# Three more transposes by DMA in a retention and feed-forward layer

**Profiler page.** The page is one execution under the profiler, slowest core; times in us unless marked ns, Lnnn a source line. Parts: engine busy times, 40 slices in busy tenths (PEclk is TensorE's granted clock), DMA queues, the critical chain, the costliest instruction groups (busy, mean ns, idle before and its releaser), DMA issues.

```text
span 1092.4 us, 20094 instructions; the slowest of 8 cores (1089.1 to 1092.4 us)
## 1 busy us (share of the span) xinstructions
PE 1054.8 (97%) x5923; PEld 550.0 (50%) x6031; DVE 738.0 (68%) x1834; ACT 403.9 (37%) x736; POOL 176.9 (16%) x267
## 2 busy tenths in 40 slices
PE   4999999999999999999999999999999999999994
PEld 3455555455444455455444455455544454455772
DVE  3346777666667776666667776666767776667685
ACT  2364433333333333333332333333332333336782
POOL 5011111110111111110111111110111111111240
PEclk9999999999999999999999999999999999999897
DMA  9999445344555543344455443433445443339588
GB/s 193 188 186 169 100 119 118 77 84 98 97 107 107 106 88 91 78 88 94 97 106 108 107 89 93 87 77 96 92 107 107 106 95 90 78 93 323 165 331 286
DMA packets 171816, 134.37 MB, mean 123 GB/s; under 512 B 146110, under 2 KB 146238, under 8 KB 169664
## 3 DMA queue, kind: packets, MB, share of 16 engines
q1 hardware_dynamic: 167904, 112.49, 42.6%
q0 software_dynamic: 3376, 20.46, 10.4%
q10 hardware_dynamic: 432, 0.14, 0.0%
HBM read 82.98 MB, written 31.46 MB: 105 GB/s over the span
## 4 chain that ended last, share of the span: by engine, by line
PE 93%; DMA 3%; DVE 1%; issue 1%; POOL 0%; ACT 0%; DVEq 0%; POOLq 0%; ACTq 0%
PE PA L537 59%; PE PA L554 19%; PE PO L634 3%; PE PO L648 2%; PE PO L637 2%; DMA w_sb<-wqkvg 2%; PE PS L621 1%; PE PT L608 1%; PE PT L582 1%; PE PA L874 1%; PE PA L852 1%; PE PO L874 1%; PE PA L571 1%; PE PS L852 1%; PE PO L804 0%
## 5 line engine op out<-in xcount | busy, mean ns | idle before, releaser
L537 PE MATMUL PA<-w_sb,zT 128*128 128x512 bf16 x2804 | 663.3, 379 | 6.7 <-ACT zT L1307 2.7
L537 PEld LDWEIGHTS PA<-w_sb,zT 128*128 128x128 bf16 x2880 | 278.7, 98 | 283.1 <-issue 3.0
L554 PE MATMUL PA<-wp_sb,aog 128*128 128x512 bf16 x939 | 210.7, 379 | 1.1
L1347 ACT ACTIVATE v_sb<-PA,dneg 128x256 bf16<-128x256 f32 x124 | 58.9, 475 | 325.7 <-PE PA L537 324.8
L1043 DVE TENSOR_TENSOR sT<-PS,mask 128x512 bf16<-128x512 f32 x64 | 44.2, 691 | 161.5 <-PE PS L621 161.4
L554 PEld LDWEIGHTS PA<-wp_sb,aog 128*128 128x128 bf16 x960 | 93.8, 98 | 106.8
L1354 ACT ACTIVATE gate<-PA 128x512 bf16<-128x512 f32 x124 | 74.0, 597 | 141.5 <-PE PA L537 141.4
L971 DVE BATCH_NORM_STATS2 gst<-aog 128x6 f32<-128x256 bf16 x120 | 51.0, 425 | 79.6 <-ACT aog L1365 79.6
L1036 DVE SCALAR_TENSOR_TENSOR U<-U,dc,PO 128x256 bf16<-128x256 bf16 x240 | 99.5, 475 | 2.5 <-PE PO L648 2.2
L1365 ACT ACTIVATE aog<-PO 128x512 bf16<-128x512 f32 x120 | 70.9, 592 | 0.6 <-PE PO L637 0.6
L986 DVE TENSOR_SCALAR aog<-aog,gmv,grs 128x256 bf16<-128x256 bf16 x240 | 64.1, 342 | 1.5 <-POOL grs L421 1.5
(11 more groups left out here) (266 smaller groups left out, 1005.7 us busy)
## 6 DMA issues: line engine op xcount, KB each, us to landing
x<-x SPq DMA_DIRECT2D x29, 512.0 KB, 4.3
xp<-x SPq DMA_DIRECT2D x28, 512.0 KB, 3.3
w_sb<-wqkvg POOLq DMA_DIRECT2D x12, 1024.0 KB, 40.4
w_sb<-xp SPq DMA_DIRECT2D x24, 512.0 KB, 12.2
out<-w_sb SPq DMA_DIRECT2D x24, 512.0 KB, 4.4
tabq<-tabs SPq DMA_DIRECT2D x29, 256.0 KB, 3.8
tabk<-tabs SPq DMA_DIRECT2D x29, 256.0 KB, 3.6
wp_sb<-wproj POOLq DMA_DIRECT2D x4, 1024.0 KB, 17.8
```

The lines of the kernel that those rows point to most:

```text
L537: mm = E.matmul(PA[n % 3][:], zT_of(t)[:, k * 128:(k + 1) * 128], w_sb[:, nb, k, :], start=(k == 0), stop=(k == KF - 1))
L554: mm = E.matmul(PA[n % 3][:], g, wp_sb[:, vt, h * 512:(h + 1) * 512], start=(vt == 0), stop=(vt == 15))
L1347: E.activation(v_of(t)[:, h * 256:(h + 1) * 256], PA[n % 3][:, 0:256], AF.Copy, scale=dneg[:, h:h + 1])
```

**Timings so far.**

- time, median of 3 runs: 1093.46 us (1092.28 to 1094.72)
- the profiled execution: 1093.99 us, span 1092.4 us on its slowest core
- TensorE busy: 1054.8 us, 97%
- VectorE, ScalarE busy: 738.0 us (68%), 403.9 us (37%)
- granted TensorE clock, mean: 0.991 on that core
- chain that ended last: PE 93%, DMA 3%, VectorE 1%
- transposes by DMA, issue to landing: median 3.1 us (gated outputs, 54), 3.8 us (z, 27)
- issue of one transpose on SyncE: 1.23 to 1.45 us
- reloads of x into weight tiles: 24, 512 KB each, landing 2.7 to 15.2 us after issue

**Task.**

```python
z = layernorm(x)                                   # 4096 x 1024
q, k, v = split(z @ W_qkv)                         # 1024, 1024, 2048 columns
q, k = rotary(q), rotary(k)
out = ((q @ k.T) * decay_mask) @ v                 # causal, per head
normed = groupnorm(out)                            # per head
x = x + (silu(z @ W_g) * normed) @ W_proj
zf = layernorm(layernorm(x))                       # feed-forward input
e = argmax(softmax(bn(mean_over_time(zf)) @ Wr + br))   # one expert for the row
x = x + gate * (relu(zf @ W_down[e] + b_down[e]) @ W_up[e] + b_up[e])
```

**Patch.** Normalised tile 4 and the gated outputs of tiles 2 and 30 are no longer transposed by TensorE and copied by ScalarE. SyncE's queue transposes them, where the loop does so for the tiles between. The counts that others wait for follow the constants.

```diff
-PZ, PQK, PG = 5, 4, (0, 1, 2, NT - 2, NT - 1)
+PZ, PQK, PG = 4, 4, (0, 1, NT - 1)
...
-             ("g0", 0), ("g1", 0), ("z", 4), ("q", 3), ("k", 3), ("g0", 1), ("g1", 1),
-             ("g0", 2), ("g1", 2)]
-    order += [("q", NT - 1), ("k", NT - 1), ("g0", NT - 2), ("g1", NT - 2), ("g0", NT - 1), ("g1", NT - 1)]
+             ("g0", 0), ("g1", 0), ("q", 3), ("k", 3), ("g0", 1), ("g1", 1)]
+    order += [("q", NT - 1), ("k", NT - 1), ("g0", NT - 1), ("g1", NT - 1)]
...
-        return [("ggT0", 16 * (t - 2)), ("ggT1", 16 * (t - 2))]
+        return [("ggT0", 16 * (t - 1)), ("ggT1", 16 * (t - 1))]
...
             state(2, 0)
-            tz(4)
             block_qkvg(3, 9)
...
             block_proj(1, 1)
-            tg(2, 0)
-            tg(2, 1)
...
             state(i - 1, 3)
-            tg(i - 1, 0)
-            tg(i - 1, 1)
             scores(i, 1)
...
-            ev_zT(4)
...
-            ev_g(2, 0)
-            ev_g(2, 1)
...
-            ev_g(i - 1, 0)
-            ev_g(i - 1, 1)
```

**Estimate beforehand.** It took TensorE, busy 97% of the span, as the limit nearly everywhere. The last tile's work 4.6 us later, plus 1 us for the clock, less 0.4 us for tile 4, gave about +5 us: 1098.5 us, range 1095.3 to 1103.0.

**Outcome.** Run time went up by 1.2%.

| | before | after |
|---|---|---|
| time, median of 4 runs each, same chip | 1092.87 us | 1106.09 us |
| ratio, 95% interval | | 1.0121 (1.0108 to 1.0133) |
| the profiled execution, span of its slowest core | 1093.99 us, 1092.4 us | 1107.07 us, 1105.5 us |
| granted TensorE clock, core 2 | 0.991 | 0.988 |
| reloads of x into weight tiles: first issue | 975.86 us | 991.68 us |

The change makes the kernel 13.2 us slower. Where some runs of a kernel had one die slow at a lower clock, its ratio and interval leave them out, while its median may hold them, which moves it by less than 0.4 us.

The account below looks back on a forecast made before the run.

Parts of the forecast that it names:

- main cause: SyncE's queue before the end: the 24 reloads of x stand behind tile 30's transposes and start near 991, 15 us late.
- The eight transposes of tile 4: TensorE: tile 4 keeps its gain of 0.4 us, its transfer issued near 111 us and wanted near 138 us.
- Tile 2: Near 139 to 144 us: late transposes stall TensorE's third output pair by about 1 us, giving the gain back: net nothing.
- Tile 30's sixteen transposes: TensorE, at tile 30's place: sixteen transposes fewer save 0.9 us.
- Tile 8's reload: Lands near 1007 us, nine tiles taking 14 us at 332 GB/s; last group norm near 1008, what follows 4.6 us later.
- The clock: TensorE after idling some 6 us before its last transposes and projection: 1 us added for a lower clock.
- The prediction's other outcome: Tile 8's reload still lands before 1002 us, reloads running well above 332 GB/s; only the saving stays, 1091.5 us.

**Why the prediction was wrong: the right main cause, too small a size.**

The prediction was 1098.5 us, range 1095.3 to 1103.0; the kernel took 1106.09 us against 1092.87. The direction and the main cause were right. The main cause of the loss: SyncE works in program order, and tile 30's second transpose waits for a gating that ends at about 990 us, so the 24 reloads of x behind it start at 991.7 instead of 975.9 us. The ninth of them, tile 8, is read by VectorE ahead of the last tile's group norm, and TensorE waits 9.4 us for what follows that. With tile 30 alone moved to the DMA the kernel took 1107.59 us beside 1096.09 us for the kernel before on that chip, 11.5 us more (ratio 1.0109). The kernel before with only a wait for that gating put ahead of the reloads, and no transpose moved, took 1105.40 us, 9.3 us more (ratio 1.0092).

On the traced core the 13.1 us come together like this, by how far TensorE's work stands behind the kernel before at each point:

- Start to 137 us. The eight transposes of tile 4 gave 0.45 us, as the prediction said (0.4); another 0.3 us is a difference in the start of the two executions.
- Tile 2, which the prediction called "net nothing": net 1.75 us lost. It gave 3.1 us from the issue of the second transpose to its landing; it was 4.85 us, the transposes ended near 145 us and not near 144, and TensorE stalled for 2.5 us and not for 1. With tile 30 back on TensorE and tiles 2 and 4 left with the DMA, the kernel took 1098.28 us, ratio 1.0023 (1.0013 to 1.0034).
- Tile 30's sixteen transposes gave 0.9 us, as said. TensorE is 0.1 us behind there.
- Tile 8's reload. This is the step that failed most. The prediction divided nine tiles' 4.7 MB by 332 GB/s, 14 us, and had tile 8 landed near 1007 us from a start near 991, which is 2 us more than its 14 us and has no term for them. VectorE could use the tile at 1011.89 us, 20.2 us after the first issue, so that TensorE idled 9.4 us where 6 were said. It took the rate of one later stretch for a train that delivers tile after tile. The kernel before moved only 261 and 270 GB/s in the first ten microseconds of the same reloads. In the run with the wait alone, 5.41 MB had moved, at a mean of 277 GB/s, when the ninth tile was complete: at that rate the nine tiles alone need 17.0 us, and the 0.69 MB beyond them make up the other 2.5 us. That run needed 19.5 us as well, so the transposes' packets are not the reason.
- The clock. TensorE idled from about 1005.5 to 1014.9 us; its granted clock was 1.00 up to 1010 us, 0.71 in 1010 to 1012 and 0.50 in 1012 to 1014 us, the 1.2 GHz level, and 1.00 again in 1019 to 1024 us. Eight transposes then took 1.01 us instead of 0.61, and the delay grew by 1.4 us, from 9.2 to 10.6 us. Over the eight cores the stretch from the first to the second group of transposes of the last tile grew by 1.4 to 2.9 us, so the prediction's 1 us, for which it showed no row, was low. The Trainium skill, TensorE: Matmul & The Clock Gate, Part 1, says that the throttled clock is the default and that activity lifts it; the fall to 0.50 in the idle stretch and the 1.00 after it agree.
- The tail. The prediction had no term for it, and it cost 2.5 us on this core. Reloads that start 16 us late in full engines also end late: the DMA share was 0.96 up to 1039 us, and the gather of the expert's weights, issued at 1037.54 us, landed 6.30 us later, where before it was issued at 1027.13 us into a DMA share of 0.01 and landed after 3.4 us. TensorE waited 2.0 us for it, and its clock was at 0.66 in the 5 us behind. Only three of the eight cores show this wait. The slowest core of the kernel with tile 30 alone moved does not; there the low clock behind the first wait cost 2.4 us.

The prediction's other outcome, 1091.5 us if tile 8 had landed in time, does not follow from its own terms either: with tile 2 at net nothing, tiles 4 and 30 save 1.3 us, which gives 1092.2 us.

The tail can cost more than that. When VectorE was made to read tiles 8 to 12 after the last projection, the 9.4 us wait vanished, yet the kernel took 1105.37 us beside 1096.19 us for the kernel before (ratio 1.0085, where the changed kernel has 1.0121), and 7.7 us more than the kernel before with the same edit (1097.71 us). TensorE then waited 4.5 us for the gather instead, and 4.5 to 6.1 us over the eight cores. Two readers stand behind the late reloads, and of what one of them no longer costs, the other takes a part. Some 2.2 us of the 7.7 are the net cost of tiles 2 and 4, by the run that left only these with the DMA.

The order in the queue is what matters most, not the transposes: with nine reloads placed ahead of tile 30's transposes, two runs took 1100.4 us beside 1096.1 us for the kernel before. That is not free either: the transposes then land behind 4.7 MB of reloads and stall TensorE for 2.9 us on the slowest core, and the cost at tile 2 stays. How much of the slow first microseconds of the reloads is the memory, the eight cores starting together, or SyncE's issuing was not told apart; nor is it shown why tile 2's second transpose landed late.

**What to carry to other kernels.**

Before a transfer is moved to an in-order DMA queue, look at what stands behind it there and what it waits for: a late operand holds up every load behind it, though the engines are free. Price such a delay at each reader of the held-up loads, in order of time, down to small transfers that will meet the end of the train; removing one reader's wait may only uncover the next. In a train of large loads, do not take the n-th to be complete after n sizes over the best bandwidth seen: here it was 19.5 us instead of 14, and the rate of the same loads in their first microseconds would have said 17.

**What the runs showed of the hardware.**

Nine reloads of 0.52 MB, issued in order on one queue, were not complete in 14.2 us (4.72 MB at the 332 GB/s of a later stretch) but in 19.5 us, with 5.41 MB moved. The Trainium skill, DMA: Bandwidth & Descriptors, Two DMAs through the same engine are not ordered, says that nothing orders transfers across the 16 engines; that 0.69 MB beyond the nine tiles had moved by then agrees with it.

A gather issued on GpSimd's queue took 3.4 us into idle DMA engines, 6.30 us behind SyncE's reloads in one kernel and 8.50 us in another. A transpose pair on SyncE's own queue landed 8.15 us after the second's issue behind nine reloads, against a median of 3.1 us for such transposes in the kernel before. The Trainium skill, DMA: Bandwidth & Descriptors, Issuing engines are not separate DMA queues, says that transfers of all issuers run on the same 16 engines and interleave; these numbers agree.

The same stall differed from core to core in one execution. In the changed kernel the wait behind tile 2's transposes held TensorE 1.0 and 1.1 us on two cores, whose second transpose landed after 3.4 and 3.5 us, at a DMA share of 0.76 and 0.79 from 136 to 146 us. On the other six it was 2.4 to 2.9 us, with landings of 4.8 to 5.3 us at a share of 0.92 to 1.01.
